# VectorE normalises a norm's rows right behind its moments, ahead of the masks and state copies of the same slot

### Which function is being tuned?

```python
def step(carry, qkv):            # for each token, GAMMA = 0.99
    S_K, C_QV, G = carry
    C_prev = GAMMA * C_QV
    k_C = einsum('bhk,bhkv->bhv', k_t, C_prev)
    G = GAMMA * G + k_t[..., :, None] * k_C[..., None, :]
    S_K = GAMMA * S_K + k_t[..., :, None] * k_t[..., None, :]
    C_QV = C_prev + q_t[..., :, None] * v_t[..., None, :]
    o_t = einsum('bhk,bhkv->bhv', q_t, einsum('bhij,bhjv->bhiv', S_K, C_QV) - G)
...
x = x + layernorm(attn(layernorm(x)))
h = silu(lin(n, w1)) * lin(n, w2)     # n = layernorm(x)
h = gelu(lin(h, h1)); h = gelu(lin(h, h2))
x = x + layernorm(lin(h, w3))
```

### What was edited?

In VectorE's program, for each slot: the second part of each norm now stands right behind the first, ahead of `wt` and of the copy of the state (`skbd`). In the first slot `low_half(0)` moves with it; no masks are in that slot.

```diff
@@ -861,6 +861,10 @@
                     fill(*f)
                 for norm in norms(slot):
                     moments(*norm)
+                if slot == FIRST_SLOT:
+                    low_half(0)
+                for norm in norms(slot):
+                    normalise(*norm)
                 if before:
                     s, u, j, g0, c, cu = before
                     dve.wait_ge(s_w, s + 1)
@@ -871,10 +875,6 @@
                     tt(skbd[:, g0:g0 + 2].rearrange("p g r h f -> p (g r) h f"),
                        sk_v[:, g0:g0 + 2].rearrange("p g r f -> p (g r) f").unsqueeze(2).to_broadcast([P, 4, 2, 2 * DK]),
                        skmask.unsqueeze(1).to_broadcast([P, 4, 2, 2 * DK]), ALU.mult).then_inc(s_skbd, 1)
-                if slot == FIRST_SLOT:
-                    low_half(0)
-                for norm in norms(slot):
-                    normalise(*norm)
                 if slot == FIRST_SLOT:
                     for n in range(1, NPROJ // 2):
                         low_half(n)
```

### Where does the old version spend its time?

The page is one execution under the profiler, slowest core; times in us unless marked ns, Lnnn a source line. Parts: engine busy times, 40 slices in busy tenths (PEclk is TensorE's granted clock), DMA queues, the critical chain, the costliest instruction groups (busy, mean ns, idle before and its releaser), DMA issues.

```text
span 261.9 us, 7239 instructions; the slowest of 8 cores (257.1 to 261.9 us)
## 1 busy us (share of the span) xinstructions
PE 209.6 (80%) x3089; PEld 187.9 (72%) x3089; DVE 144.3 (55%) x341; ACT 125.3 (48%) x235; POOL 100.0 (38%) x119
## 2 busy tenths in 40 slices
PE   6698859998978575979987484999998585969990
PEld 2597748897957464878976384889998474849980
DVE  3556793695893722426674931452576941281664
ACT  3226326887244546475543446376353533314820
POOL 1199623879500315547301413817302061190011
PEclk9689777999986976899999857699999977697996
DMA  6996000000000000000000000000000000000001
GB/s 126 251 280 205 3 1 5 1 3 5 1 3 3 0 3 0 3 0 3 5 1 3 20 0 0 4 3 3 3 3 3 23 1 3 0 0 3 0 14 34
DMA packets 5825, 6.64 MB, mean 25 GB/s; under 512 B 544, under 2 KB 3872, under 8 KB 5792
## 3 DMA queue, kind: packets, MB, share of 16 engines
q1 hardware_dynamic: 5792, 6.15, 8.6%
HBM read 5.62 MB, written 0.52 MB: 23 GB/s over the span
## 4 chain that ended last, share of the span: by engine, by line
PE 50%; DVE 23%; ACT 12%; issue 9%; POOL 2%; DMA 2%; POOLq 0%; SPq 0%; ACTq 0%; DVEq 0%
PE ps_f L341 8%; PE ps_f L342 8%; PE ps_aw L394 5%; PE ps_x L413 5%; PE ps_f L340 4%; PE ps_aw L357 4%; PE ps_x L368 3%; DVE dm L857 2%; DVE pm L856 2%; DVE wt L867 2%; DVE xn L770 2%; ACT right L625 2%; DMA left<-w_left 2%; ACT left L615 2%; PE ps_f L518 2%
## 5 line engine op out<-in xcount | busy, mean ns | idle before, releaser
L918 POOL TENSOR_TENSOR root<-ve,minus_half 128x2 f32<-128x2 f32 x16 | 11.1, 691 | 88.4 <-DVE ve L752 67.7
L691 ACT ACTIVATE left<-ps_x 32x512 f32<-32x512 f32 x32 | 18.8, 589 | 30.3 <-PE ps_x L413 30.1
L923 POOL TENSOR_TENSOR right<-right,table 128x512 f32<-128x512 f32 x12 | 15.3, 1279 | 44.7 <-ACT right L625 44.6
L867 DVE TENSOR_TENSOR wt<-ps_aw,table 128x1024 f32<-128x1024 f32 x16 | 19.6, 1222 | 19.5 <-PE ps_aw L394 19.3
L856 DVE TENSOR_TENSOR pm<-ps_aw,table 128x1024 f32<-128x1024 f32 x16 | 19.5, 1222 | 10.5 <-PE ps_aw L357 10.4
L394 PE MATMUL ps_aw<-right,left 64*128 64x128 f32 x256 | 20.8, 307 | 3.1 <-DVE dm L857 2.0
L394 PEld LDWEIGHTS ps_aw<-right,left 64*128 64x128 f32 x256 | 17.6, 209 | 5.8 <-issue 4.6
L793 DVE TENSOR_TENSOR vn<-ps_f,table 128x256 f32<-128x256 f32 x16 | 6.8, 423 | 24.5 <-ACT kn L634 24.5
L857 DVE TENSOR_TENSOR dm<-ps_aw,table 128x1024 f32<-128x1024 f32 x16 | 19.4, 1214 | 0.0
L357 PE MATMUL ps_aw<-right,left 32*128 32x128 f32 x256 | 18.6, 283 | 0.8 <-POOL flag L946 0.8
L413 PE MATMUL ps_x<-pm,kn 128*32 128x128 f32 x256 | 19.2, 298 | 0.0
(11 more groups left out here) (201 smaller groups left out, 638.8 us busy)
## 6 DMA issues: line engine op xcount, KB each, us to landing
table<-tables SPq DMA_DIRECT2D x1, 744.0 KB, 8.0
left<-w_left SPq DMA_DIRECT2D x2, 256.0 KB, 6.7
left<-w_kv SPq DMA_DIRECT2D x2, 256.0 KB, 7.4
gel<-w SPq DMA_DIRECT2D x2, 256.0 KB, 10.2
pre<-h SPq DMA_DIRECT2D x2, 256.0 KB, 9.7
ot<-h SPq DMA_DIRECT2D x2, 256.0 KB, 8.9
x<-h SPq DMA_DIRECT2D x2, 256.0 KB, 9.6
out<-outt SPq DMA_DIRECT2D x4, 128.0 KB, 2.1
```

The source lines that it names most:

```text
L691: m = fn(left[q:q + DK, u % 2, g0:g0 + 2, :, cu * P:(cu + 1) * P].rearrange("p g r t -> p (g r) t"), x_v[q:q + DK, :, :], ACT.Copy)
L867: tt(heads(wt), aw_v, per_head(tri), ALU.mult).then_inc(s_wt, 1)
```

### What were the times without the change?

| | us |
|---|---|
| median of three runs | 264.78 |
| the three runs | 261.38, 264.78, 264.97 |
| the profiled execution's own time | 263.71 |
| its span, slowest core (3) | 261.9 |
| busy: TensorE / VectorE / ScalarE / GpSimd | 209.6 / 144.3 / 125.3 / 100.0 |
| granted TensorE clock of the eight cores | 0.867 to 0.909 |

### What was expected?

The prediction took the kernel to be bound by VectorE and TensorE passing work to and fro, with TensorE waiting for wt. Losses of 0.5, 1.7 and 3 us made 5.2, less 0.7 for ScalarE stalls: 269.3 us, range 265.0 to 274.0.

### What happened to the run time?

Change in run time: +6.1%.

| | before | after |
|---|---|---|
| median, us | 264.32 (261.38 to 264.97, 4 runs) | 279.63 (277.72 to 280.56, 4 runs) |
| ratio after / before | | 1.0607, 95% interval 1.0492 to 1.0722 |
| profiled execution, own time / span of core 3 | 263.71 / 261.9 | 277.72 / 275.9 |
| median span of the eight cores | 259.4 | 275.1 |
| granted TensorE clock, median of the cores | 0.899 | 0.859 |

A forecast was written before the change was run, and what follows sets the result against it.

The forecast's parts named there:

- The side: Whole kernel: slower, 269.3 us; chances 0.47 slower by over 2%, 0.48 within 2%, 0.05 faster by over 2%.
- A slot with two norms loses 0.5 us: First kind of slot: wt ends at about 74.7 instead of 72.0, pm comes at 76.9 instead of 76.47 us.
- The slot with one norm before the branch loses 1.7 us: Second kind of slot, little work behind its norm: some 2.0 us put before wt, 0.3 hidden, about 1.7 lost.
- 2.0 of delay to `wt`: Second kind of slot: root wait of 0.7 to 0.9 us plus 1.15 us of normalising put before wt.
- the wait for GpSimd's flag: Second kind of slot: GpSimd's flag releases TensorE's scores at 88.60; its slack hides 0.3 us of the delay.
- The other five slots lose 0.3 to 1 us each, 3 us in all: Remaining slots with a norm and a pair: 3 us lost, VectorE's 19.5 us idle before wt hiding part.
- Every duration taken as it was before: Slot estimates: used durations from the timelines before the change, such as 2.65 us for normalising two norms.
- the forecast's 1.15 us for a norm: Second kind of slot: normalising priced at 1.15 us, from a norm without residual in the first slot's timeline.
- Stalls on ScalarE absorb 0.7 us: Whole kernel: 0.7 us taken off the 5.2 us sum for stalls on ScalarE that absorb it.
- The norms at the end of the program don't move: End of the program: these norms have no masks to pass, so they stay in place.
- The 5.2 us of the forecast's own sum before its deduction: Whole kernel: the slot losses of 0.5, 1.7 and 3 us together, before 0.7 us comes off.

### Why the prediction fell short: the right wait, two of its costs left out, a third of the size

**The main cause.** The change makes `wt`, the mask that TensorE waits for before it computes the outputs of one pair and the scores of the next, wait for a norm that nothing needs before the next slot. With the norm moved behind `wt` alone, and still ahead of the state copy, the kernel took 263.04 us, a ratio of 0.9996 to before; with it ahead, 279.63 against 264.32. TensorE's waits for `wt` grew from 5.4 to 24.5 us.

Point by point:

- *The side.* Forecast 269.3 us (265.0 to 274.0), slower, since the normalising had run while TensorE worked and would now be waited for. The side and the wait held, though the forecast put 0.48 on a time within 2% of before and 0.47 on a slower one; 279.6 us lies outside the range. The forecast loss of 5 us was 16.
- *A slot with two norms loses 0.5 us.* Slot 5, from which this was worked out, lost 0.5 us (10.33 to 10.82) on the slowest core and five others. On two cores TensorE's clock was halved behind the same stop of 2.50 us, and the slot lost 2.3. The 0.5 holds only where the clock stays up, which the forecast did not ask.
- *The slot with one norm before the branch loses 1.7 us*, 2.0 of delay to `wt` less 0.3 that the wait for GpSimd's flag hides. It lost 3.3. `wt` came 3.1 us later behind the moments and not 2.0, as one step of 0.15 us took 1.21 beside GpSimd. The flag's wait of 0.77 us fell away whole, which hid more than the 0.3. The outputs and the scores took 1.7 us longer at half clock. The moments came 0.7 us earlier behind the masks: TensorE's transposes no longer waited 1.27 us for xn, and the four of q and p behind them took 0.60 us for 1.06.
- *The other five slots lose 0.3 to 1 us each, 3 us in all.* This is the step that failed. Slots 1, 9, 10, 13 and 14 lost 2.0, 0.6, 3.9, 0.0 and 4.1 us, 10.6 in all on the slowest core. Slot 14 was taken at 1 us at most, but has no state copy and no reduction behind its masks, so VectorE had no other work there to give the time back with: with the clock kept up by matmuls on constants in the wait and GpSimd held, that slot still took 6.26 us from the moments to the next masks where before it took 3.88.
- *Every duration taken as it was before.* Two terms were missing from the sum for that reason. First, TensorE's clock: behind the long waits it stood at 1.2 instead of 2.4 GHz, and the 16 score matmuls of the next slot took 2.08 us instead of 1.16. With matmuls on constants in four of the waits, and nothing else changed, the kernel fell from 279.63 to 273.31 us. The sum had priced TensorE's stop by its length and not by what it does to the work behind it. Second, VectorE's small instructions next to GpSimd's: 0.15 us became 1.21, and 0.60 became 1.56. Holding GpSimd until the norms were made brought 272.56 us. Such rows could be seen before the change (0.98 us for one `newton` in slot 6, 0.96 in slot 10), but the forecast's 1.15 us for a norm was taken from slot 5, where nothing was stretched. They were the price of the place right behind the root, where GpSimd goes on to its next product.
- *Stalls on ScalarE absorb 0.7 us.* Small as forecast: the stretches behind slots 2 and 11 came out 0.4 and 0.5 us shorter, but that behind slot 7, with 3.6 us of TensorE's waits for ScalarE before, 0.6 us longer, and that behind slot 15 1.2 us longer. In these two the granted clock was 0.64 and 0.68, against 0.74 and 0.87 before.
- *The norms at the end of the program don't move.* So it was on the slowest core: 42.7 us from the last `wt` to the end before, 42.2 after. Over the eight cores this stretch was 38.8 to 42.7 us before and 38.7 to 42.3 after.

With both aids together, constants multiplied in the long waits and GpSimd held, the kernel took 266.12 us, ratio 1.0077, and the kernel before with the same hold of GpSimd 261.15, ratio 0.9937. The 1.4% between them, 3.7 us, is a low figure for the pure order of the work: the constants' matmuls also lift the clock above what before had (0.917 against 0.899, median core of a profiled execution), and the two intervals leave it open by some 1.7 us either way. The 5.2 us of the forecast's own sum before its deduction are not at odds with it. The rest, about 12 us, goes with the two costs that the forecast left out, the halved clock and VectorE's steps beside GpSimd's. Which of the two is the greater is not shown. The constants gave 4.9 us alone and 8.2 with GpSimd held (1.0387 less 1.0077); the hold gave 5.8 alone and 9.1 with the constants (1.0421 less 1.0077), of which it gives 1.7 without the change too. In the three slots that lost most the clock was the greater (4.3 to 4.9 us against 2.5 to 3.1), in slot 1 GpSimd: with it held the slot took 8.6 us, and 13.2 without.

On the clock, the Trainium skill, page "TensorE: Matmul & The Clock Gate", section "What's actually happening", says that a gate passes the clock according to how busy the engine has been recently. This case's traces agree: the 16 score matmuls behind a stop of 5.26 us took 2.08 us, and 1.16 with constants multiplied in that stop.

### What carries over to other kernels?

Between two pieces of work on a side engine, run first the one for which the main engine stands still, even if the other is ready and short. Price a new wait of TensorE as its length plus, where it is as long as those here, the work behind it at the halved clock, and price an instruction that moves by the rows of its new neighbours, not by its own undisturbed duration. A slot gives time back only if the engine has other work to fill it with: check this for each slot, not for the one that was read, and on every core, as one core can keep its clock where another loses it.

### What did the runs show of the hardware?

- Stops of 3.02, 3.93, 5.25 and 5.26 us (behind slots 1, 14, 10 and 6 after the change) were each followed by 16 score matmuls in 2.08 us. The one of 2.50 us behind slot 5 was not on six cores (1.16 us), and was on two (2.08 us), so the length of the stop alone does not settle it. With GpSimd held, a stop of 3.56 us was followed by outputs at full clock (0.65 us) and scores at half (2.08 us): the fall can come a little behind the stop.
- Beside GpSimd's products of 1.03 to 1.30 us, VectorE's small steps on `newton` and `rstd`, its `tensor_scalar` on 128x128 and its addition in SBUF took up to a product's length longer, while `wt`, which reads PSUM, stayed at 1.21 to 1.23 us in all 16, also where a product ran beside it for 1.0 us (slot 1, `wt` at 32.88 us and GpSimd's `kk` at 32.84). GpSimd's products kept their length. The Trainium skill, page "SBUF — State Buffer", section "Who interferes with whom", has these two engines share a pair of ports under an exclusive lock, which takes in VectorE's instructions with two inputs in SBUF and its two-port modes. The trace agrees: the 1.56 us of two instructions that take 0.60 end with GpSimd's product that began at 151.13 us, and in the slots in which GpSimd was held these instructions kept to 0.15 to 0.19 and 0.60 us.
